# Moving two of three map subtractions of the interaction stage from GpSimd to VectorE

## What was changed

The subtractions for `m_lo[:, 0, :]` and `m_lo[:, 1, :]` go from GpSimd to VectorE. VectorE makes `m_lo[:, j, :]` behind the low parts of output group j, for j = 0, 1, 2; before, it made the third alone, behind group 2. All waits for the low parts go by VectorE's semaphore, which now counts three for a branch. GpSimd keeps two small memsets.

```diff
@@ sync
                     if m == 0 and h == 0 and n + 1 < N:
-                        sp.wait_ge(m_lo_pool, 2 * n + 2)
+                        sp.wait_ge(m_lo_dve, 3 * n + 2)
                         for r in range(2):
                             load_w(n + 1, r)
@@ gpsimd
             pool.memset(least[:, :], LEAST * 1e-3).then_inc(made, 1)
-            for n in range(N):
-                for x in range(2):
-                    pool.wait_ge(m_hi_done, 3 * n + x + 1)
-                    pool.tensor_tensor(m_lo[:, x, :], maps[:, x, :], m_hi[:, x, :].bitcast(F32),
-                                       ALU.subtract).then_inc(m_lo_pool, 1)
@@ vector
             def subtract_maps(n):
                 for r in range(2):
                     dve.wait_ge(w_in[r], 16 * (n + 1))
-                wait(dve, m_lo_dve, n)
+                wait(dve, m_lo_dve, 3 * n)
...
-            def low_m(n):
-                dve.wait_ge(m_hi_done, 3 * n + 3)
-                dve.tensor_tensor(m_lo[:, 2, :], maps[:, 2, :], m_hi[:, 2, :].bitcast(F32), ALU.subtract).then_inc(m_lo_dve, 1)
+            def low_m(n, x):
+                dve.wait_ge(m_hi_done, 3 * n + x + 1)
+                dve.tensor_tensor(m_lo[:, x, :], maps[:, x, :], m_hi[:, x, :].bitcast(F32), ALU.subtract).then_inc(m_lo_dve, 1)
...
                     low_a(k, j, 2, 0, a_sum[:, :])
-                    if h == 0 and j == 2:
-                        low_m(n)
+                    if h == 0 and j < 3:
+                        low_m(n, j)
@@ tensor
                         for x in range(3):
-                            if h == 0 and x < 2:
-                                pe.wait_ge(m_lo_pool, 2 * n + x + 1)
-                            elif h == 0:
-                                pe.wait_ge(m_lo_dve, n + 1)
+                            if h == 0:
+                                pe.wait_ge(m_lo_dve, 3 * n + x + 1)
                             product(m, x, range(DT - 1))
```

More of the change, by code:

```diff
@@ L1103, in interact @@
         m_hi_done = sem("m_hi_done")
-        m_lo_pool = sem("m_lo_pool")
         m_lo_dve = sem("m_lo_dve")
```

## What the kernel has to compute

```python
# B = 1024 rows, N = 4 branches, D = 512
sr, si = enc(x), enc(e)                              # two encoders
out_r, out_i = attention(sr, si)                     # [B, N, D]
attn_r = out_r @ Wo_r.T + bo_r
attn_i = out_i @ Wo_i.T + bo_i
R = einsum('bnd,ned->bne', attn_r, int_Wr) - einsum('bnd,ned->bne', attn_i, int_Wi)
I = einsum('bnd,ned->bne', attn_r, int_Wi) + einsum('bnd,ned->bne', attn_i, int_Wr)
phase = arctan2(Ii * Rj - Ri * Ij, Ri * Rj + Ii * Ij)
f = cos(phase) * strength[..., None]
sup_r = einsum('bijd,bjd->bd', f, R)                 # sup_i likewise, with I
...                                                  # norm, measurement, top MLP
```

## Where the time went without the edit

| | us |
|---|---|
| time, median of 3 runs (lowest to highest) | 3107.3 (3106.62 to 3107.55) |
| time of the profiled execution | 3106.24 |
| its span in the trace | 3104.4 |
| TensorE busy | 2928.6 (94%) |
| VectorE busy | 1454.5 (47%) |
| ScalarE busy | 1028.7 (33%) |
| GpSimd busy | 800.9 (26%) |

### Profiler output for the unedited kernel

How to read it: one execution, slowest core, us unless ns; L and a number is a source line. 1 busy time by engine, 2 the same in 40 slices (tenths; PEclk the granted TensorE clock), 3 DMA queues, 4 the chain that set the end, 5 groups by cost and what they waited for, 6 DMA issues and landing times. The chain is left out here.

```text
span 3104.4 us, 41624 instructions
## 1 busy us (share of the span) xinstructions
PE 2928.6 (94%) x14816; PEld 2378.5 (77%) x14816; DVE 1454.5 (47%) x1617; ACT 1028.7 (33%) x1315; POOL 800.9 (26%) x338
## 2 busy tenths in 40 slices
PE   8999999999999999999799999999789999969998
PEld 7888788787888878788588888888667877835666
DVE  2135544312115545511244444454457777687970
ACT  3222423322112332511233333333335445412433
POOL 4444444344444444444330000000111011000000
PEclk9999999999999999999899999999989999989999
DMA  4332244544322234454423233332443653476310
GB/s 150 101 95 95 88 142 135 179 153 129 95 95 96 94 99 151 129 149 135 177 83 105 85 81 81 108 108 82 159 156 138 235 183 143 191 286 251 150 56 1
DMA packets 236952, 401.16 MB, mean 129 GB/s; under 512 B 16834, under 2 KB 150978, under 8 KB 227139
## 3 DMA queue, kind: packets, MB, share of 16 engines
q1 hardware_dynamic: 235122, 391.55, 38.5%
q10 hardware_dynamic: 720, 8.39, 0.7%
q0 software_dynamic: 1024, 0.07, 0.1%
HBM read 289.84 MB, written 110.10 MB: 129 GB/s over the span
## 5 line engine op out<-in xcount | busy, mean ns | idle before, releaser
L208 POOL TENSOR_TENSOR w_lo<-raw,w_hi 128x1024 fp32r<-128x1024 f32 x264 | 655.5, 2483 | 828.7 <-ACT w_hi L224 828.7
L418 PE MATMUL acc<-act_hi,w_hi 128*128 128x512 f32 x1600 | 628.6, 393 | 30.4 <-DVE act_lo L380 13.8
L419 PE MATMUL acc<-act_lo,w_hi 128*128 128x512 f32 x1600 | 625.3, 391 | 0.0
L420 PE MATMUL acc<-act_hi,w_lo 128*128 128x512 f32 x1600 | 625.2, 391 | 0.0
L224 ACT ACTIVATE w_hi<-raw 128x1024 fp32r<-128x1024 f32 x264 | 279.4, 1058 | 914.7 <-PE acc L420 902.5
L418 PEld LDWEIGHTS acc<-act_hi,w_hi 128*128 128x128 f32 x1600 | 302.2, 189 | 99.6 <-issue 16.9
L419 PEld LDWEIGHTS acc<-act_lo,w_hi 128*128 128x128 f32 x1600 | 302.2, 189 | 63.3 <-issue 1.0
L420 PEld LDWEIGHTS acc<-act_hi,w_lo 128*128 128x128 f32 x1600 | 302.0, 189 | 63.0
L910 PE MATMUL proj<-s_hi,wt_hi 128*128 128x512 f32 x512 | 205.5, 401 | 19.9 <-DMA s_lo<-s_scratch 15.6
L328 DVE TENSOR_SCALAR stage<-acc,bias 128x512 fp32r<-128x512 f32 x64 | 47.7, 746 | 368.1 <-PE acc L420 367.6
L661 POOL TENSOR_TENSOR pt<-w_t,mask 128x2048 f32<-128x2048 f32 x16 | 60.4, 3774 | 599.9 <-DVE w_t L861 599.9
(11 more groups left out here) (208 smaller groups left out, 4744.9 us busy)
## 6 DMA issues: line engine op xcount, KB each, us to landing
raw<-in_enc_w SPq DMA_DIRECT2D x264, 512.0 KB, 3.5
s_scratch<-stage SPq DMA_DIRECT2D x128, 256.0 KB, 4.3
s_hi<-s_scratch SPq DMA_DIRECT2D x16, 1024.0 KB, 4.8
s_lo<-s_scratch SPq DMA_DIRECT2D x16, 1024.0 KB, 6.8
o_scratch<-o_out SPq DMA_DIRECT2D x128, 128.0 KB, 2.4
o_scratch<-o_low SPq DMA_DIRECT2D x128, 128.0 KB, 2.4
head_o_hi<-o_scratch SPq DMA_DIRECT2D x16, 1024.0 KB, 8.4
head_o_lo<-o_scratch SPq DMA_DIRECT2D x16, 1024.0 KB, 10.4
```

The lines of the kernel that those rows point to most:

```text
L208: pool.tensor_tensor(dst, raw[:, u, :], hi.bitcast(F32), ALU.subtract).then_inc(lo_done, 1)
L418: pe.matmul(acc[u][:, :], wh, hi[:, kk, :], start=kk == 0, stop=False)
L419: pe.matmul(acc[u][:, :], wh, lo[:, kk, :], start=False, stop=False)
L420: last = pe.matmul(acc[u][:, :], wl, hi[:, kk, :], start=False, stop=kk == KT - 1)
```

## Expected

TensorE was taken to bound the interaction stage, stopping only for late `a_raw` copies. Four branches × 4.25 us gave 17.0 us less, 3107.3 - 17.0 = 3090.3 us; predicted 3090.5 us, between 3086 and 3098.

## Timing with the edit

The kernel now needs 0.58% less time.

The changed kernel takes 3088.7 us (median of 6 runs, 3084.5 to 3092.3) against 3107.0 us before (6 runs, 3102.0 to 3111.4). The ratio is 0.9942, with a 95% interval of 0.9932 to 0.9953: 18 us less. The profiled execution took 3085.72 us, with a span of 3083.9 us.

The account below looks back on a forecast made before the run.

Parts of the forecast that it names:

- 4.25 us are lost per branch, four branches, 17.0 us: Interaction stage: second branch's last `a_raw` copy starts at 2406.71, not 2402.46; the change recovers this in all four branches.
- The copy waits for the low parts of the output group before the last: Interaction stage, first half of attention output: ScalarE's `a_raw` copy waits for VectorE's earlier `a_lo`; no separate size.
- The change removes both GpSimd subtractions, and with them both stretched ones: Each interaction branch: GpSimd keeps VectorE from its operands, 3.95 us instead of 0.69; without its subtractions the stretches go.
- VectorE keeps up, with 0.4 us to spare: Interaction stage, per output group: VectorE's operations, including one added of 2.29 us, take 5.05 us against TensorE's 5.44 us.
- Nothing given back later: After the interaction stage: the whole 17.0 us gain stays, since the last stage starts behind this one.
- The strongest way to slower: Interaction stage: `a_lo` stretch remains, added subtractions lengthen the chain to `a_raw`, 18.3 us more; slower overall had chance 0.02.

## Looking back

### Why the prediction was right on the time, and which step missed

The forecast was 3090.5 us, between 3086 and 3098; the measured time is 3088.7 us.

**The main cause.** In the kernel before, GpSimd's subtraction of two SBUF tiles (4.6 us) held up VectorE's next subtraction of two SBUF tiles until it had ended: 0.69 us became 3.48 and 3.95 us in the second branch, and 3.0 to 4.0 us twice in each of the others. That made ScalarE's copies late, and TensorE stood still for a free PSUM tile. With the same GpSimd subtractions added to the changed kernel, unused, the time went up from 3088.7 to 3113.7 us; with memsets at least as long (5.56 us) in their place it stayed at 3086.5 us. So the reads do it, not the work or the order of delivery. The Trainium skill says the same under SBUF — State Buffer, section "Who interferes with whom": a VectorE instruction with two SBUF inputs contends with a GpSimd instruction that reads SBUF, not with one that only writes it. The traces agree: beside a GpSimd subtraction the low part took up to 4.87 us, beside GpSimd memsets 0.69 us. Instructions with one of two inputs in PSUM kept their length beside a GpSimd subtraction, 0.69 and 0.75 us.

**"4.25 us are lost per branch, four branches, 17.0 us": right, a little small.** The loss is the time from the first to the last of a branch's eight copies, less the 19.04 us that TensorE's own pace gives. The profiled pair shows 4.77, 4.25, 5.89 and 4.27 us, 19.2 in all, of which 0.1 is left. The forecast took the second branch for all four. The first and third lost more because TensorE's granted clock fell after it had stood still. The stretches of the kernel before that hold the longest stand of the first branch, of the third with 2 us of it alone, and of the second (us, PE busy, PEld, DVE, ACT, POOL, granted clock, DMA share, GB/s):

```profile
2284.00:2290.00 6.00, 3.75 (x9) 2.93 (x10) 3.59 (x6) 4.66 (x6) 0.00 (x0) 0.72 0.00 0
...
2512.00:2518.00 6.00, 4.07 (x12) 3.21 (x13) 3.60 (x6) 5.58 (x8) 0.00 (x0) 0.76 0.00 0
2516.00:2518.00 2.00, 2.00 (x6) 1.54 (x6) 1.94 (x3) 1.76 (x3) 0.00 (x0) 0.50 0.00 0
```

```profile
2400.00:2406.00 6.00, 5.12 (x22) 4.24 (x23) 4.43 (x5) 5.74 (x10) 0.00 (x0) 1.00 0.08 29
```

A granted clock of 0.50 is 1.2 GHz, 1.00 is 2.4 GHz. The forecast had no term for the clock. What decides whether it falls stays open: it fell behind stands of 2.58 and 2.56 us (first and third branch) and not behind 2.52 and 2.54 us (second and fourth), but with the unused GpSimd subtractions added it did not fall in the second branch behind a stand of 3.48 us.

**"The copy waits for the low parts of the output group before the last": this step missed.** Such a wait is in the code, but it is not the one that ends last. In the second branch of the kernel before, the low parts of the first output group were done at 2390.89, and the copy they guard, the fifth, started at 2400.16. VectorE's row of the last of these low parts, then ScalarE's rows of what it did in between:

```profile
2390.19 0.70 DVE L1286 TENSOR_TENSOR a_lo<-a_sum,a_hi 128x512 fp32r<-128x512 f32 x1
...
2397.82 0.63 ACT L1209 ACTIVATE a_hi<-a_sum 128x512 fp32r<-128x512 f32 x1 [3.38 <-DVE a_sum L1291]
2398.36 1.89 ACT L1197 ACTIVATE m_hi<-head_maps 128x2048 fp32r<-128x2048 f32 x1
2400.16 0.67 ACT L1202 ACTIVATE a_raw<-wops,wo_b 128x512 f32<-128x512 f32 x1
```

It stood 3.38 us for `a_sum` of the *same* output group, which VectorE makes behind the stretched low part, then made the high part of the third map (1.89 us), and only then the copy. The link is the order of the queues, not the semaphore that the forecast named. The sum came out all the same, because it was read from the copies' starts and not built from this link.

**"The change removes both GpSimd subtractions, and with them both stretched ones": right, and each had a share.** In the second branch of the kernel before, TensorE stood twice, 1.10 us for the third copy, which came late by the first stretched low part, and 2.52 us for the fifth, late by both:

```profile
2392.59 0.50 PE L1345 MATMUL wops<-head_o_hi,head_wo_hi 128*128 128x512 f32 x1 [1.10 <-ACT a_raw L1202]
...
2400.88 0.50 PE L1345 MATMUL wops<-head_o_hi,head_wo_hi 128*128 128x512 f32 x1 [2.52 <-ACT a_raw L1202]
```

With only the first subtraction left on GpSimd the first stand was as before (1.12 us), the second was gone, and 1.43 us were lost, of the 4.25 us with both; the kernel took 3092.2 us. So about a third of this branch's loss goes to the first and the rest to the second. The first meets a ScalarE that has idle time; the second is followed there by a map's high part of 1.9 us. With only the second left the kernel took 3108.9 us and lost 4.6 to 6.1 us a branch, as much as with both, but that is not the second one's share in the kernel before: GpSimd's subtraction, begun during VectorE's added map subtraction, took 5.51 us in place of 4.60, the low part behind it 4.87 us in place of 3.95, TensorE stood 2.9 us, and the granted clock fell in all four branches instead of two. The shares do not simply add.

**"VectorE keeps up, with 0.4 us to spare": right.** After the change an output group takes VectorE 5.44 us with 0.46 us of pauses in it (0.15 and 0.31), and with the subtractions removed and nothing added in their place the kernel took 3087.5 us, the same. The third low part was ready at 2393.86, before the last copy (2394.30) and so before the first product.

**"Nothing given back later": not resolved.** The copies of the last unit end 22.6 us earlier in the profiled pair, the span 20.5 us; 3.5 us of the 22.6 arose before this stage, in code that did not change. From the last copy to the end the kernel before took 415.5 us and the changed one 417.6, but the five other kernels that were run, with the same later code, lie between 415.7 and 417.7 with no order in it. The medians differ by 18.2 us, within run-to-run scatter of the 19.1 us that the stage shows.

**The strongest way to slower**, a stretch of other cause that stays, with VectorE's added work on top (3125.6 us), did not happen: the stretch went with GpSimd's reads.

### What to carry to other kernels

A helper engine that is far from busy can still cost time: look for VectorE instructions of one form whose lengths differ, and see whether the long ones end just behind a GpSimd instruction. Here moving 38 us of GpSimd work to the busier VectorE lowered even VectorE's busy time. Weigh such a stretch by where it falls in the chain to the bounding engine, not by its length: here a subtraction stretched by 2.8 us, ahead of a ScalarE with idle time, cost 1.4 us a branch, and one stretched by 4.2 us further on cost 4.6 to 6.1 us, of which 2.9 us were TensorE's stand and most of the rest a lower clock. If work must stay on GpSimd beside VectorE, these runs favour work that only writes SBUF, or VectorE instructions with an input in PSUM.

### What the runs showed of the hardware that was not expected

- The hold works both ways: in this stage every held VectorE instruction ended 0.54 to 0.56 us after GpSimd's, and a GpSimd subtraction that began during VectorE's map subtraction took 5.51 us in place of 4.60. It shows as a longer instruction, not as idle time before it.
- A short stand of TensorE can cost more than itself. With the second subtraction left on GpSimd, the granted clock of the second branch fell to a mean of 0.61, part of the time at 1.2 and part at 2.4 GHz, in the 6 us behind a stretch in which TensorE was busy for 3.06 us, and this branch lost 6.13 us. The rows of that kernel, in order, with the columns as above:

```profile
2379.00:2391.00 12.00, 12.00 (x54) 9.95 (x53) 10.17 (x8) 8.56 (x11) 5.25 (x1) 1.00 0.23 88
2391.00:2397.00 6.00, 3.06 (x11) 2.16 (x10) 3.56 (x6) 4.50 (x6) 0.25 (x1) 0.82 0.00 0
2397.00:2403.00 6.00, 6.00 (x18) 4.72 (x17) 4.50 (x5) 3.52 (x6) 0.00 (x0) 0.61 0.23 63
2403.00:2409.00 6.00, 6.00 (x28) 4.94 (x27) 4.19 (x5) 1.95 (x3) 0.00 (x0) 1.00 1.03 389
```

- GpSimd's memset of 128x2048 fp32 took 1.81 us, its subtraction of the same size 4.60 us, VectorE's 2.29 us. The Trainium skill, under GPSIMD Engine Reference, "Performance versus the Vector engine", gives 4497 and 2293 ns for the addition of two tiles of 2048 elements; the trace agrees within 3%.
